# Graph kernel: attention maximum kept as a running minimum while the edge counts are split, projection beside the edge scatter

**Trace summary.** How to read it: one execution, slowest core, us unless ns; L and a number is a source line. 1 busy time by engine, 2 the same in 40 slices (tenths; PEclk the granted TensorE clock), 3 DMA queues, 4 the chain that set the end, 5 groups by cost and what they waited for, 6 DMA issues and landing times. The chain is left out here.

```text
span 7383.9 us, 136988 instructions
## 1 busy us (share of the span) xinstructions
PE 5061.5 (69%) x29737; PEld 3371.0 (46%) x29737; DVE 4644.6 (63%) x11367; ACT 3229.9 (44%) x9253; POOL 3275.7 (44%) x3737
## 2 busy tenths in 40 slices
PE   8300004776450078788898999996999996999995
PEld 4100001222430033334444777775777775777774
DVE  9300005998649999892201777776777775777776
ACT  0000003555332178681000566664666664666664
POOL 2777773110100000000000777775777775777774
PEclk9655557999675599899999999998999998999998
DMA  0000001112963221126675777776777776777775
GB/s 17 2 2 2 2 2 45 72 74 92 410 236 131 86 72 67 55 70 224 215 263 198 184 188 185 185 185 149 181 187 186 185 186 152 185 187 186 185 185 127
DMA packets 943707, 1023.08 MB, mean 139 GB/s; under 512 B 134596, under 2 KB 818113, under 8 KB 924252
## 3 DMA queue, kind: packets, MB, share of 16 engines
q1 hardware_dynamic: 810732, 732.74, 33.4%
q0 software_dynamic: 127664, 286.49, 14.9%
q10 hardware_dynamic: 5184, 2.38, 0.1%
HBM read 714.11 MB, written 414.33 MB: 153 GB/s over the span
## 5 line engine op out<-in xcount | busy, mean ns | idle before, releaser
L1816 POOL DMA_INDIRECT hop_tail_rows<-nodes,hop_tail_at x2496 | 2366.6, 948 | 2824.7 <-DVE hop_tail_at L1964 2078.3
L1922 ACT ACTIVATE hop_ex<-hop_ps_logit,hop_neg_max 128x128 f32<-128x128 f32 x2496 | 882.4, 366 | 804.3 <-DVE hop_neg_max L1992 747.2
L342 POOL DMA_INDIRECT slots<-sort_rec,sort_pos_i x806 | 777.5, 965 | 379.3 <-issue 245.5
L2022 DVE SCALAR_TENSOR_TENSOR hop_state<-hop_state,hop_scale,hop_ps_sum 128x128 f32<-128x128 f32 x2496 | 862.1, 345 | 67.4 <-PE hop_ps_sum L1865 1.1
L1865 PEld LDWEIGHTS hop_ps_sum<-hop_rt,hop_exT 128*128 128x128 f32 x4992 | 652.5, 192 | 310.7 <-issue 150.7
L1879 PE MATMUL hop_ps_logit<-hop_right,hop_left 128*128 128x128 f32 x4992 | 723.1, 288 | 0.0
L1858 PE MATMUL hop_ps_right<-hop_rtT,graph_kw 128*128 128x512 f32 x1248 | 691.0, 636 | 0.9 <-ACT hop_rtT L1909 0.9
L2003 DVE TENSOR_TENSOR hop_rt<-hop_tail_rows,hop_ps_rel 128x512 f32<-128x512 f32 x624 | 429.3, 688 | 402.2 <-DMA hop_tail_rows<-nodes,hop_tail_at 372.5
L1266 PE MATMUL asum_ps<-asum_e_all,asum_lhs 128*99 128x416 f32 (+3 forms) x1600 | 574.6, 503 | 153.4 <-DVE asum_e_all L1229 153.4
L1879 PEld LDWEIGHTS hop_ps_logit<-hop_right,hop_left 128*128 128x128 f32 x4992 | 604.2, 191 | 141.3 <-issue 141.3
L1865 PE MATMUL hop_ps_sum<-hop_rt,hop_exT 128*128 128x128 f32 x4992 | 661.0, 276 | 6.1 <-ACT hop_exT L1914 6.1
(11 more groups left out here) (447 smaller groups left out, 9989.6 us busy)
## 6 DMA issues: line engine op xcount, KB each, us to landing
state<-hop_state SPq DMA_DIRECT2D x624, 258.0 KB
hop_left<-left SPq DMA_DIRECT2D x2496, 64.0 KB
cum<-count_cum POOLq DMA_DIRECT2D x368, 391.0 KB
layers_cnt<-cnt SPq DMA_DIRECT2D x75, 1562.5 KB, 6.8
hop_kinds<-type_rows SPq DMA_DIRECT2D x207, 384.0 KB
cntT<-split_cntT POOLq DMA_DIRECT2D x25, 1600.0 KB, 31.8
hop_tail_rows<-nodes,hop_tail_at POOLq DMA_INDIRECT x2496
split_cum<-cum SPq DMA_DIRECT2D x25, 1564.0 KB, 22.8
```

What stands on the lines that cost most here:

```text
L342: pool.indirect_dma_start(d.slots, bass.IndirectOffsetOnAxis(ap=pos_i[:, j:j + 1], axis=0), rec[:, j, :].bitcast(I32), None).then_inc(scat ...
L1816: pool.indirect_dma_start(tail_rows[b][:, j, :], None, table_rows, bass.IndirectOffsetOnAxis(ap=tail_at[b][:, j:j + 1], axis=0)).then_inc( ...
L1922: act_ex = nc.scalar.activation(ex[s.slot(2)][:, at], ps_logit[s.slot(2)][:, at], ACT.Exp, bias=neg_max[s.slot(2)][:, u:u + 1], accum_out= ...
L2022: nc.vector.scalar_tensor_tensor(state[b][:, u, 0:D], was, scale[n][:, u:u + 1], ps_sum[s.slot(SUMS)][:, u * D:(u + 1) * D], ALU.mult, ALU ...
```

**Timings so far.**

- time, median of 3 runs: 7392.13 us (7384.77 to 7396.45)
- the profiled execution's own time: 7385.58 us
- its span: 7383.9 us
- TensorE busy: 5061.5 us (69%)
- VectorE busy: 4644.6 us (63%)
- GpSimd busy: 3275.7 us (44%)
- ScalarE busy: 3229.9 us (44%)
- mean granted clock of TensorE: 0.867 of full speed

**Computes.**

```python
W = jnp.einsum('b,boi->oi', coeffs_t, lin_weight)
...
xt = (x @ W.T + bias).reshape(n, H, C)
alpha_src = jnp.sum(xt * a_src, axis=-1)
alpha_dst = jnp.sum(xt * a_dst, axis=-1)
row, col = (edge_index[0], edge_index[1])
alpha = alpha_src[row] + alpha_dst[col]
alpha = jax.nn.leaky_relu(alpha, NEG_SLOPE)
amax = jax.ops.segment_max(alpha, col, num_segments=n)
ex = jnp.exp(alpha - amax[col])
denom = jax.ops.segment_sum(ex, col, num_segments=n)
alpha = ex / (denom[col] + 1e-16)
msg = xt[row] * alpha[..., None]
out = jax.ops.segment_sum(msg, col, num_segments=n)
```

**Modification.**

1. The scatter is cut: 9 of its 62 rounds stay in `sort_edges`, and the other 53 are issued in a new block, `scatter_and_project`. In that block the other engines load x, transpose it and do all of the projection. Only the destination-side head rows are still made, once as 4 rows x 3,200 (`rows`, stored to DRAM), and not as two tables broadcast to 128 partitions.
2. `split_counts` keeps the maximum as it goes, on the other orientation: the source node lies on the partition, so its attention value is a scalar per partition. ScalarE makes the mask (bf16) from the counts that are in SBUF, and VectorE takes, for each head, the minimum of `mask - alpha_src` and the table `wide` (128 x 4 x 3200 f32, updated in place). Four such operations on 128x3128 elements (NC is 3,128) per window stand in place of the degree's reduction; the degree comes from ScalarE's accumulator on the last quarter. The rings have 2 buffers, not 3.
3. `attention_max` transposes `wide` (100 blocks of 128x128) and reduces each of 25 groups over the partition's sources with `min`; behind the transposes the destination rows are loaded from DRAM by broadcast into `wide`, which then serves as `row_d`.

```diff
@@ -32,6 +32,7 @@
 BIG = 2.0 ** 100
 REL = 64
 SCAT_COLS = 13
+EARLY = 9
 Q = 4
 QC = -(-N // Q)
 NC = Q * QC
...
@@ -332,17 +330,14 @@
             pool.wait_ge(empties_set, 1)
             nc.gpsimd.memset(empty[:, :, 0:1], -1.0).then_inc(empties_set, 1)
             pool.wait_ge(empties_out, 16)
-            for r in range(rounds):
-                if r == 0 or r * SCAT_COLS == HALF:
-                    pool.wait_ge(half_ready, 1 if r == 0 else 2)
+            pool.wait_ge(half_ready, 1)
+            for r in range(EARLY):
                 if r >= 2:
                     pool.wait_ge(scattered[r % 2], 16 * SCAT_COLS * (r // 2))
                 pool.sem_inc(issue_step, 1)
                 for j in range(r * SCAT_COLS, (r + 1) * SCAT_COLS):
                     pool.indirect_dma_start(d.slots, bass.IndirectOffsetOnAxis(ap=pos_i[:, j:j + 1], axis=0),
                                             rec[:, j, :].bitcast(I32), None).then_inc(scattered[r % 2], 16)
-            for b in range(2):
-                pool.wait_ge(scattered[b], 16 * SCAT_COLS * ((rounds + 1 - b) // 2))
 
         @block.tensor
         def _(pe):
...
@@ -745,9 +740,9 @@
             ring(act, NG, CUMS, step)
 
 
-def split_counts(nc, d, k):
-
-    B = 3
+def split_counts(nc, d, k, least):
+
+    B = 2
     G = -(-W // 4)
     with ExitStack() as ctx:
         m = Core(nc, ctx, "split")
...
@@ -755,6 +750,9 @@
         edge = [m.sb(f"edge{b}", [P, QC]) for b in range(B)]
         cnt = [m.sb(f"cnt{b}", [P, NP]) for b in range(B)]
         cntT = [m.sb(f"cntT{b}", [P, NP]) for b in range(B)]
+        masked = [m.sb(f"masked{b}", [P, NC], BF16) for b in range(B)]
+        total = m.sb("total", [P, W])
+        big = m.sb("big", [P, 1])
         ps = m.ps("ps", [P, G, 512])
         cum_in = [m.sem(f"cum_in{b}") for b in range(B)]
         padding_set = m.sem("padding_set")
...
@@ -799,7 +798,22 @@
             for b in range(B):
                 nc.vector.memset(cnt[b][:, NC:NP], 0.0).then_inc(padding_set, 1)
             nc.vector.memset(edge[B - 1][:, :], 0.0).then_inc(padding_set, 1)
-            dve.wait_ge(padding_set, B + 1)
+            nc.vector.memset(big[:, :], BIG).then_inc(padding_set, 1)
+            nc.vector.memset(least[:, :, NC:NP], BIG).then_inc(padding_set, 1)
+            dve.wait_ge(padding_set, B + 3)
+
+            def lower(t, b):
+                dve.wait_ge(masks_made, t + 1)
+                first = isinstance(t, int) and t == 0
+                if not first:
+                    dve.wait_ge(lowered, t * H)
+                for h in range(H):
+                    own = k.col_s[:, bass.ds(t * H + h, 1)]
+                    if first:
+                        ins = nc.vector.tensor_scalar(least[:, h, 0:NC], masked[b][:, :], own, None, ALU.subtract)
+                    else:
+                        ins = nc.vector.scalar_tensor_tensor(least[:, h, 0:NC], masked[b][:, :], own, least[:, h, 0:NC], ALU.subtract, ALU.min)
+                    ins.then_inc(lowered, 1)
 
             def step(t, b, kk):
                 dve.wait_ge(cum_in[b], (kk + 1) * 16)
...
@@ -808,13 +822,16 @@
                 if used(kk):
                     dve.wait_ge(cnt_out[b], kk * 16)
                     dve.wait_ge(turned, (t - B + 1) * G)
-                    dve.wait_ge(degree_ready, t - B + 1)
                 nc.vector.tensor_tensor(cnt[b][:, 0:QC], cum[b][:, 0:QC], edge[(b - 1) % B][:, :], ALU.subtract).then_inc(first_ready, 1)
                 dve.wait_ge(first_ready, t + 1)
                 nc.vector.tensor_tensor(cnt[b][:, QC:NC], cum[b][:, QC:NC], cum[b][:, 0:NC - QC], ALU.subtract).then_inc(cnt_ready, 1)
-                dve.wait_ge(cnt_ready, t + 1)
-                nc.vector.tensor_reduce(k.degree[:, bass.ds(t, 1)], cnt[b][:, 0:NC], AX.X, ALU.add).then_inc(degree_ready, 1)
+                if used(kk) or b:
+                    lower(t - 1, (b - 1) % B)
             ring(dve, W, B, step)
+            dve.wait_ge(edge_ready, W)
+            nc.vector.tensor_tensor(k.degree[:, 1:W], total[:, 1:W], total[:, 0:W - 1], ALU.subtract)
+            nc.vector.tensor_copy(k.degree[:, 0:1], total[:, 0:1])
+            lower(W - 1, (W - 1) % B)
 
         @block.tensor
         def _(pe):
...
@@ -832,13 +849,19 @@
 
         @block.scalar
         def _(act):
+            act.wait_ge(padding_set, B + 2)
+
             def step(t, b, kk):
                 act.wait_ge(cum_in[b], (kk + 1) * 16)
                 if used(kk):
                     act.wait_ge(first_ready, t - B + 2)
                 elif b == B - 1:
                     act.wait_ge(first_ready, 1)
-                nc.scalar.copy(edge[b][:, :], cum[b][:, NC - QC:NC]).then_inc(edge_ready, 1)
+                nc.scalar.activation(edge[b][:, :], cum[b][:, NC - QC:NC], ACT.Copy, accum_out=total[:, bass.ds(t, 1)]).then_inc(edge_ready, 1)
+                act.wait_ge(cnt_ready, t + 1)
+                if used(kk):
+                    act.wait_ge(lowered, (t - B + 1) * H)
+                nc.scalar.activation(masked[b][:, :], cnt[b][:, 0:NC], ACT.Relu, bias=big[:, :], scale=-BIG).then_inc(masks_made, 1)
                 if used(kk):
                     act.wait_ge(cntT_out[b], kk * 16)
                 for g in range(G):
...
@@ -852,52 +875,7 @@
     return ap.broadcast_to(shape)
 
 
...
 
 
 
...
@@ -934,8 +918,26 @@
         lhs_out = m.sem("lhs_out")
         block = ctx.enter_context(nc.Block())
 
+        @block.gpsimd
+        def _(pool):
+            rounds = EC // SCAT_COLS
+            for r in range(EARLY, rounds):
+                if r * SCAT_COLS == HALF:
+                    pool.wait_ge(k.half_ready, 2)
+                pool.wait_ge(k.scattered[r % 2], 16 * SCAT_COLS * (r // 2))
+                pool.sem_inc(issue_step, 1)
+                for j in range(r * SCAT_COLS, (r + 1) * SCAT_COLS):
+                    pool.indirect_dma_start(d.slots, bass.IndirectOffsetOnAxis(ap=k.pos_i[:, j:j + 1], axis=0),
+                                            k.rec[:, j, :].bitcast(I32), None).then_inc(k.scattered[r % 2], 16)
+            for b in range(2):
+                pool.wait_ge(k.scattered[b], 16 * SCAT_COLS * ((rounds + 1 - b) // 2))
+
         @block.sync
         def _(sp):
+            sp.wait_ge(cleared, 1)
+            x = k.x[:, :].rearrange("p (w d) -> p w d", d=D)
+            sp.dma_start(x[:, 0:W - 1, :], p['x'][0:(W - 1) * P, :].rearrange("(w p) d -> p w d", p=P)).then_inc(x_in, 16)
+            sp.dma_start(x[0:TAIL, W - 1, :], p['x'][(W - 1) * P:N, :]).then_inc(x_in, 16)
             sp.dma_start(coef[:, :], p['L0_gnn_coeffs_t'].partition_broadcast(P)).then_inc(params_in, 16)
             sp.dma_start(lw[:, :, :], p['L0_gnn_lin_weight'].rearrange("b o i -> o b i")).then_inc(params_in, 16)
             sp.dma_start(raw["bias"][:, :, :], p['L0_gnn_lin_bias'].partition_broadcast(P)).then_inc(params_in, 16)
...
@@ -943,15 +945,23 @@
                 sp.dma_start(raw[n][:, :, :], p['L0_gnn_' + n].rearrange("b q h c -> (b q) (h c)").partition_broadcast(P)).then_inc(params_in, 16)
             sp.wait_ge(lhs_ready, 1)
             sp.dma_start(d.lhs.rearrange("w p f -> p w f"), lhs[:, :, :]).then_inc(lhs_out, 16)
-            sp.wait_ge(lhs_out, 16)
+            sp.wait_ge(row_ready, NCH)
+            sp.dma_start(d.rows, rows[:, :]).then_inc(lhs_out, 16)
+            sp.wait_ge(lhs_out, 32)
 
         @block.tensor
         def _(pe):
+            pe.wait_ge(x_in, 32)
+            for w in range(W):
+                mm = nc.tensor.transpose(ps[:, w // 4, (w % 4) * P:(w % 4 + 1) * P], k.x[:, w * P:(w + 1) * P], k.ident[:, :])
+                if w % 4 == 3 or w == W - 1:
+                    mm.then_inc(x_turned, 1)
             pe.wait_ge(mixes_ready, 1)
             for n, name in enumerate(names):
                 mm = nc.tensor.transpose(ps[:, 7, n * P:(n + 1) * P], mixed[name][:, :], k.ident[:, :])
             mm.then_inc(flips, 1)
             pe.wait_ge(flips_ready, 1)
+            pe.wait_ge(xT_ready, G)
             for w in range(W):
                 mm = nc.tensor.matmul(ps[:, w // 4, (w % 4) * P:(w % 4 + 1) * P], xT[:, w * P:(w + 1) * P],
                                       flipped["weight"][:, :], start=True, stop=True)
...
@@ -963,28 +973,28 @@
                 nc.tensor.matmul(ps[:, c, 0:CH], flipped["weight"][:, :], xT[:, c * CH:(c + 1) * CH], start=True,
                                  stop=True).then_inc(xtT_summed, 1)
             pe.wait_ge(xtT_ready, NCH)
-            for r in range(2 * H):
-                for c in range(NCH):
-                    if r:
-                        pe.wait_ge(row_ready, (r - 1) * NCH + c + 1)
-                    nc.tensor.matmul(ps[:, c, 0:CH], (head_s if r < H else head_d)[:, r % H, :],
-                                     xtT[:, c * CH:(c + 1) * CH], start=True, stop=True).then_inc(row_summed, 1)
+            for c in range(NCH):
```

(157 more changed lines are left out.)

**Estimate beforehand.** GpSimd was to bound the scatter and VectorE the split; 745.6 us would become 486 us, saving 259, less 8 for the cut and 10 for buffer waits: 7392 - 241 = 7151 us, range 7120 to 7195.

**Outcome.** The kernel now needs 3.9% less time.

The changed kernel takes 7097.74 us (median of 4 runs, 7095.82 to 7099.22) where the kernel before takes 7388.64 us (median of 4 runs). The ratio is 0.9605, 95% interval 0.9588 to 0.9621: 291 us or 3.95% faster. The prediction said 7151 us with a range from 7120 to 7195, so the direction was right and the gain was about 50 us larger than forecast, outside the range. The profiled execution took 7099.22 us with a span of 7096.4 us and a mean granted clock of 0.878.

A forecast was written before the change was run, and what follows sets the result against it.

The forecast's parts named there:

- The sort's other engines end as nine rounds end: Scatter cut: nine rounds (117 columns) end near 293 us, about when the rest of the sort is done.
- the projection hides behind the other rounds: 8 us charged: Projection beside the scatter: hidden behind the 53 rounds left, with 8 us charged; a block's change took 8.1 us elsewhere.
- VectorE bounds the longer split at 17.2 us a window, 430 us: Split with minimum: subtraction of 0.97 and 2.60 us plus four 3.41 us passes, 17.2 us a window, 25 windows.
- 3 us for the last mask: Split with minimum: 3 us estimated for ScalarE's last mask, on top of VectorE's 430 us.
- 8 us of block change: Behind the split: 8 us estimated for changing to the next block.
- 35 us for 100 transposes with their reductions: Behind the split: 35 us estimated for 100 transposes with their reductions.
- 10 us for the last broadcast and the ending: Behind the transposes: 10 us estimated for the last broadcast and the ending.
- 10 us given back for waits with two buffers: Whole forecast: 10 us taken off the 251 us gain for waits with two buffers, leaving 241 us.
- The rival, an in-place minimum at half rate: Split's minimum, bf16 and f32 operands: 6.8 us a pass, 100 passes add 341 us, about 7490 us; slower kernel 0.03.

**Why the kernel is faster, and why by 50 us more than forecast.**

The kernel before did three things one after the other, 745.6 us in all: a split of the counts that was bound by its transfers (288.5 us with the DMA engines full at 409 GB/s and VectorE busy for 174.4 us), the load and projection of x (112.3 us with the change of block), and an attention maximum that was bound by VectorE (344.8 us, VectorE busy 341.2 us). The changed kernel does the first and the third in 422.0 us, VectorE busy for 420.8, and 19.0 us of transposes and reductions, and hides the second behind GpSimd's scatter.

**Main cause: the minima run inside the transfers' time.** With the same masks and minima put into a block of their own behind the split, which reloads the counts and has three buffers again, the time is 7324.72 us: 227.0 us of the 291 us gained are gone. The split and the minima then take 309.0 + 340.8 us instead of 422.0 us. So the new orientation, the scalar per partition and the in-place table do not pay by themselves; a pass of the minimum costs about as much as a pass of the old maximum (327.2 us of busy time over 96 passes, 3.41 us each, against 335.3 us over 100 passes, 3.35 us each, with 3,125 columns). Whether the old orientation could have been merged with the split as well, no run shows.

**Second: the projection beside the scatter.** With all scatter rounds ahead of it, the block with the load and the projection takes the time back: 7155.86 us, 58.1 us more. The two runs together give 285 us, each within some 4 us. They need not add up to the whole of 291 us, since the broadcast head tables are gone in both, and against them stand the new transposes and the extra blocks.

**The degree** on ScalarE instead of VectorE saves nothing in a split that is bound by transfers: with the minima apart and the degree on ScalarE, VectorE waited 174.0 us for stores instead of 93.3 us in the kernel before. It is worth 87.7 us once VectorE sets the pace, as the run with the degree back on VectorE shows (7185.44 us; 25 reductions of 3.41 us are 85.3 us).

Now the steps of the prediction, which came to 241 us of gain where 291 us were measured.

1. *The sort's other engines end as nine rounds end, and the projection hides behind the other rounds: 8 us charged.* Right in that the projection hides, and right in size by luck. The last scatter started 7.0 us later and counting 5.9 us later than before. The block's change, for which the 8 us stood, made only 2.4 us of it (2.73 us of idle time instead of 0.30). Scatter instructions that took longer made 6.8 us, 5.5 us of them in two beside the projection, told below, which the prediction did not have; and the scatter had begun 2.4 us earlier (142.5 against 144.9).

2. *VectorE bounds the longer split at 17.2 us a window, 430 us, and 3 us for the last mask.* Right in mechanism, 11 us too much. The stretch took 422.0 us. The first window's four passes read only the mask and took 8.1 us in place of 13.6 us, no wait for the last mask (3 us) appears, and instructions of neighbouring groups overlap: the groups add up to 424.9 us, VectorE was busy for 420.8 us.

3. *Behind it 8 us of block change, 35 us for 100 transposes with their reductions and 10 us for the last broadcast and the ending.* This is the step that failed: 53 us were forecast, and the stretch to the finished maximum took 19.0 us, with 6.3 us behind it to the next block's first TensorE instruction: 25.3 us in all.
   - The transposes were priced far too high, at 35 us with their reductions. The prediction does not say from which rows; 100 times the mean of one (312 ns in the changed kernel) would be 31 us. That mean is how long an instruction is in flight. Instructions overlap, so what a stream of them costs is busy time over count: 13.9 us / 100 = 0.14 us, part of it at the lower clock. The kernel before had the same reading to offer, in the 104 such transposes of its next block: 14.06 us for all, with a mean of 0.30 us (rows below). From the sixth window on VectorE's reductions set the pace and not TensorE (20 of them in 12.13 us, 0.61 us each, without a wait). With every transpose made twice the stretch grew by only 6.7 us, and 8 transposes took 0.873 us: 0.109 us each at the higher clock.
   - The change of block cost VectorE's side almost nothing. The last pass ended near 2257.55, and TensorE's first transpose began at 2257.88. The 8.1 us read from the end of the scatter stood for a block that ends with DMA under way; here the last stores had landed by 2246, 12 us ahead. With the minima of two of the four heads left out the split was bound by the transfers again, and then 8.2 us passed from VectorE's last pass to the next block's first reduction. What a block's change costs depended on whether transfers were still under way at its end.
   - The broadcast's ending came, but behind the maximum: its five loads (6.55 MB) kept the DMA engines full until about 2281, and the next block's TensorE started 6.3 us after the maximum, 5.7 us more than before.

   The rows of the kernel before on such transposes, a group (busy us, mean ns of one) and a stretch (start us, duration us):

```profile
L1122 PE MATMUL rows_ps<-all_ident,all_amax 128*128 128x128 f32 x200 | 26.4, 301 | 366.1 <-PEq L1041 355.3 <-PEq L138 10.7
2575.95 14.06 PE L1122 MATMUL rows_ps<-all_ident,all_amax 128*128 128x128 f32 x104 [355.32 <-PEq L1041]
```

4. *10 us given back for waits with two buffers.* Not needed. Apart from the first load VectorE waited for nothing in the split. With VectorE's work cut to two heads, two buffers still kept the DMA engines at 1.01 and 395 GB/s.

5. *The rival, an in-place minimum at half rate (6.8 us a pass, 7490 us).* It did not come: a pass took 3.47 us from start to end, about what the prediction took for it (3.41 us). The Trainium skill, page "Vector Engine (DVE) Microarchitecture Reference", section "Points that are easy to get wrong", says that this kind of instruction halves its throughput with two non-bf16 SBUF sources. Here one source is bf16. The kernel before has the case with two f32 sources: its attention sum takes 1.98 us for 1,664 columns (0.84 columns a ns, against 3,128 in 3.47 us, 0.90 a ns), so the trace does not agree with a halving.

```profile
L1239 DVE SCALAR_TENSOR_TENSOR asum_e_all<-att_pos_row,asum_lhs,asum_low 128x1664 f32<-128x1664 f32 x100 | 197.5, 1977 | 9.3 <-ACT asum_low L1189 7.1 <-PE asum_ps L1266 2.2
```

The sum closes on the traces: 241 us forecast, + 11 (split) + 34 (stretch behind it) + 10 (two buffers) + 2.3 (8 charged for the cut, 5.7 found at the first step of the split) - 5.7 (later start of the next block) = 292.6 us. By the traces the lead is 293 us at the attention sum's loads (2595.03 against 2301.89), 292.8 us at the first hop and 288 us at the last matmuls of the third; the span is 287.5 us shorter. Some 5 us get lost in the three hops, which the change does not touch. From their first to their last matmul with the key weights they took 3233.3 us before and 3237.9 us after, and between 3231.9 and 3241.0 us in the other five kernels' profiled executions, all with the same code there; why they vary stays open.

**What to carry to other kernels.**

Two neighbouring stages of which one fills the DMA engines and the other one compute engine can be worth merging, even where the merged loop has fewer buffers: what is won is the time in which the one waits while the other works, read from a table by stage (here VectorE was busy for 174 of 288 us and then for 341 of 345 us), not from the shares of the whole span. Price a stream of pipelined instructions by busy time over count and not by the mean of one (0.14 us against 0.31 us here), and a change of block by whether transfers are under way at its end (0.3 us to the next block's first transpose without, 7.1 us with). Once the merged loop is bound by one engine, each pass taken off that engine is paid in full until the transfers bind again: 87.7 us for the degree, and with half of the minima left out the split stopped at 299 us, full of transfers, with 260 us of VectorE's work in it.

**What the runs showed of the hardware.**

VectorE can hold up GpSimd's DMA issue. Beside the projection two scatter instructions took 3.19 and 4.22 us instead of 0.96 us. The timeline of both engines in the changed kernel:

```profile
337.17 3.49 DVE L1028 TENSOR_TENSOR proj_xT<-proj_xt,proj_att_src_mix 128x3200 f32<-128x3200 f32 x1 [4.78 <-PE proj_ps L973]
338.31 3.19 POOL L930 DMA_INDIRECT slots<-edges_rec,edges_pos_i  x1 [0.30 <-issue]
340.70 3.49 DVE L1029 TENSOR_REDUCE all_col_s<-proj_xT 128x100 f32<-128x3200 f32 x1
341.80 0.95 POOL L930 DMA_INDIRECT slots<-edges_rec,edges_pos_i  x1 [0.30 <-issue]
343.06 0.96 POOL L930 DMA_INDIRECT slots<-edges_rec,edges_pos_i  x1 [0.30 <-issue]
344.22 3.49 DVE L1028 TENSOR_TENSOR proj_xT<-proj_xt,proj_att_dst_mix 128x3200 f32<-128x3200 f32 x1
344.32 4.22 POOL L930 DMA_INDIRECT slots<-edges_rec,edges_pos_i  x1 [0.30 <-issue]
```

Both long ones end 0.8 us after a TENSOR_TENSOR with two SBUF sources ends (340.66 to 341.50, and 347.71 to 348.54), while the reduction of the same length let two instructions through in 0.95 and 0.96 us. This is what the Trainium skill describes on the page "SBUF — State Buffer", section "SBUF: two separate sides": VectorE with two SBUF inputs and a GpSimd operation that reads SBUF share one pair of ports as an exclusive lock. The trace agrees for GpSimd; VectorE's own two took 3.49 us, no longer than with the projection behind the scatter. Together the two long ones cost 5.5 us. With the projection behind the scatter no scatter instruction after 293 us took more than 1.0 us, but no run here took these VectorE instructions alone away. Nor is a second SBUF source needed to hold GpSimd up: in the sort of the kernel before, beside conversions of 128x1104 f32 to bf16 with one source, scatter instructions took 1.42 to 1.74 us (285.8 to 293.0).

TensorE's clock rose during nothing but transposes. TensorE had been idle for 22 and 23 us before them. In the run with every transpose made twice (first two lines, us, busy us and counts, granted clock, DMA share, GB/s) the granted clock was 0.50, the lower level (1.2 GHz), up to 2261.0 and 1.00, the higher one (2.4 GHz), from 2261.5 to 2281. The changed kernel (last two lines) went from 0.50 to the higher level between 2263 and 2265.

```profile
2257.00:2265.00 8.00, 6.95 (x50) 6.98 (x51) 4.19 (x6) 0.00 (x0) 0.00 (x0) 0.74 0.00 1
2265.00:2300.00 35.00, 28.07 (x240) 27.86 (x239) 23.96 (x42) 0.00 (x0) 0.00 (x0) 0.90 0.55 188
...
2256.00:2262.00 6.00, 4.12 (x20) 4.15 (x21) 4.07 (x5) 0.00 (x0) 0.00 (x0) 0.50 0.00 1
2262.00:2276.00 14.00, 9.77 (x82) 9.53 (x80) 13.60 (x24) 0.00 (x0) 0.00 (x0) 0.87 0.90 319
```

Windows of 4 transposes came 0.85 us apart at the lower level in the changed kernel, 0.21 us a transpose; windows of 8 came 0.87 us apart at the higher one in the other, 0.11 us a transpose. The Trainium skill, page "TensorE: Matmul & The Clock Gate", section "Part 4: PE-mode transpose", says that the full clock does not engage for TensorE's transpose mode. Here it did for instructions that the kernel makes with `nc.tensor.transpose`; the rows name them MATMUL and do not show the mode.
